# Adding expert outputs into DRAM rows that already hold the residual

## The chip, the cores and the metric

The kernel runs on one core of a Trainium2 chip, as one launch. The metric is device time in microseconds (us): the median of three runs. The engines are called by the profile's names: PE (matrix products), DVE (VectorE), ACT (ScalarE), POOL (GpSimd), SP (SyncE, which only issues DMAs here). Every engine runs its own instruction list in order, and the lists are tied by semaphores.

## The reference, cut to what matters

There are 4 sequences of 512 tokens with 256 features, all float32. Four stages follow each other, and each adds to the residual `x`:

```
x = x + xattn0(layernorm(x), ctx)      # one 16-wide head
x = x + ffn0(layernorm(x))             # 8 experts, 2 per token, relu squared, width 512
x = x + xattn1(layernorm(x), ctx)      # 16 causal heads
x = x + ffn1(layernorm(x))             # 12 experts, 3 per token, exact gelu, width 1024, biases
```

In `ffn0` a token's row is multiplied by its expert's score (zero unless the expert was chosen) before the first product, so the expert's output needs no weight. In `ffn1` the weight multiplies the output: `y = gelu(x @ Wup + bup) @ Wdown + bdown`, and the result is the sum over the three chosen experts of `softmax(top 3 logits) * y`.

## The kernel before

`x` ([128, 16, 256], token t*128+p in row t of partition p) stays in the on-chip memory from start to end. Layer 0 is an attention stage (`DVE` and `PE` loops over two sequences at a time) and an expert stage; layer 1 the same, with one sequence per turn of its attention loop.

**Routing.** `choose` finds the top experts of a sequence's 512 tokens and their one-hot rows; `places` turns the ranks that PE computes (`ranks`) into slots, and POOL's `scatter` writes each token's normalised row once per chosen expert into the DRAM tensor `sorted_x`, 128 rows per indirect DMA. A row carries, behind its 256 features, its token's destination (`R_TOK`), its experts (`R_EXP`) and, in layer 0, their scores (`R_W`). `blocks` cuts the sorted rows into blocks of 256: 23 in layer 0 and 35 in layer 1. In layer 1 `choose` keeps the top logits in `topk`; `blocks(1)` makes the softmax weights of all tokens from them, with one exponential on ACT, and keeps them in `wtop`.

**Experts.** `experts(i)` on each engine runs over the blocks with two sets of buffers. SP loads a block's rows (`xsc`) and its expert's weights. DVE's `set_x` prepares the rows, PE's `turn` transposes them, `up` and `down` are the two products, each with high and low halves of float32 (ACT and DVE split weights and activations). For block j the results leave this way: in layer 0 ACT's `take_y` copies them from the accumulators to `ysb` (L836); in layer 1 DVE's `take_y` adds `bdn` on the way (L1275). DVE's `set_dest` turns the destinations into integers (L1249). POOL's `store` waits for `y_ready` and `dest_ready`, issues two indirect DMAs of 128 rows of 1 KB each (L980) into the DRAM tensor `token_y`, waits until both have landed (`y_stored`, L981) and counts `y_out` up (L982). There is one row in `token_y` per token and chosen expert, so each row is written once. `set_dest(j)`, and in layer 0 `take_y(j)`, wait until the store of block j-2 has been counted. In DVE's step j, `set_dest(j)` is the first instruction, and everything else of DVE stands behind it.

**Gather and combine.** When all stores of a layer are counted, SP loads `token_y` into `gat` with one DMA per sequence (L428), 1 MB each in layer 0 and 1.5 MB in layer 1; in layer 0 the load of the first context tile for the next attention is issued second. DVE's `combine` adds the pieces to `x`: 32 adds of 128x256 in layer 0 (L1325), which stand between the first steps of the next attention's front, and 48 multiply-adds in layer 1 (L1327), at the kernel's end. After each sequence of layer 1 ACT stores 512 KB of `x` to `out` (L953).

Of the kernel before, what the change touches and what calls it, by code (L numbers as in the profile page):

```python
# [36 lines left out]
    [0, P, P, P, P, 8, DH, E1, NB1, P, E1, 2 * NT, BT // P]).tolist()  # L37
# [6 lines left out]
def constants():  # L44
# [13 lines left out]
    for i, k in enumerate((K0, K1)):  # L58
        c[:, C_TOK + i * NT:C_TOK + (i + 1) * NT] = BT + k * (np.arange(NT)[None, :] * P + p[:, None])
# [25 lines left out]
STEPS_ATTN1 = 26  # L85
# [4 lines left out]
def build(nc, A, out):  # L90
    with ExitStack() as ctx:
# [8 lines left out]
        token_y = nc.dram_tensor("token_y", (BT + K1 * B * S, D), F32, kind="Internal").ap()  # L100
# [43 lines left out]
        topk = sb("topk", [P, NT, K1])  # L144
# [5 lines left out]
        wtop = sb("wtop", [P, K1, NT])  # L150
        wsum = sb("wsum", [P, NT])
# [44 lines left out]
        with ExitStack() as scope:  # L196
# [8 lines left out]
            wrow = mb("wrow", [P, BT // P, K0])  # L205
# [4 lines left out]
            bdn = [mb(f"bdn{i}", [P, D]) for i in range(2)]  # L210
            wraw = [mb("wraw_up", [P, 2048]), mb("wraw_down", [P, 2048])]
# [4 lines left out]
        with ExitStack() as scope:  # L216
            gat = scope.enter_context(nc.sbuf_tensor("gat", [P, NT, K1 * D], F32))
# [25 lines left out]
        out_stored = sem("out_stored")  # L243
        route = []
        moe = []
        for i in range(2):
# [7 lines left out]
                "y_ready", "dest_ready", "y_out", "y_stored")})  # L254
# [3 lines left out]
        out_v = out.rearrange("b (t p) d -> p (b t) d", p=P)  # L258
# [66 lines left out]
        def _(sp):  # L325
            def ctx_load(b, place, s):
                sp.dma_start(ctxT[place][:, :, :], A["ctxT"].rearrange("(c p) n -> p c n", p=P)[:, :, bass.ts(b, S)]).then_inc(s, 16)

            for dst, src in loads:
                sp.dma_start(dst, src).then_inc(weights_in, 16)  # L330
# [8 lines left out]
            for e in (E0, E1):  # L339
                zero_rows(sp, e * ROOM, zeroed)  # L340
            for b in range(2, B):

                sp.wait_ge(kv_psum, 2 * (b - 1))
                ctx_load(b, b % 2, (ctx_even, ctx_odd)[b % 2])

            def expert_loads(i):
# [41 lines left out]
                def load_bias(j, par):  # L388
                    if i == 1:
                        e = expert(j)  # L390
                        hold(M["y_ready"], j + 1)
                        sp.dma_start(bdn[par][:, :], A["L1_ffn_bdown"][bass.ds(e, 1)].broadcast_to((P, D))).then_inc(M[("dbias_even", "dbias_odd")[par]], 16)
# [16 lines left out]
                load_down(1, 1)  # L409

# [25 lines left out]
            with sp.Fori(1, B) as b:  # L436
# [4 lines left out]
                ctx_load(b, 0, ctx_in)  # L441
            expert_loads(1)
# [3 lines left out]
        def _(pe):  # L446
# [94 lines left out]
            def experts(i):  # L541
# [4 lines left out]
                PARTS = ((0, 0), (0, 1), (1, 0))  # L546
                pe.nop().then_inc(M["y_psum"], 2)
# [27 lines left out]
                def down(j, par):  # L575
                    pe.wait_ge(M["down_ready"], 2 * j + 2)
                    pe.wait_ge(M["h_ready"], j * CH + (CH + 2))
                    pe.wait_ge(M["y_ready"], j + 1)
# [164 lines left out]
        def _(act):  # L743
# [47 lines left out]
            def experts(i):  # L791
# [73 lines left out]
                if i == 0:  # L865
                    take_y(NB - 2, 1)
                    take_y(NB - 1, 0)
# [18 lines left out]
            def batch(b, last_one=False):  # L886
# [29 lines left out]
                for h in range(NH):  # L916
                    if h < NH - 1:
                        exps(h + 1)
                    take_probs(h)
                    if h % HG == 0 and h:  # L920
# [22 lines left out]
            batch(0)  # L943
            with act.Fori(1, B - 1) as b:
                batch(b)
            batch(B - 1, last_one=True)
            tails(act, 1, range(1, E1, 2))
            act.wait_ge(route[1]["exp_in"], 1)
            act.activation(wtop[:, :, :], wtop[:, :, :], ACT.Exp).then_inc(route[1]["exp_ready"], 1)
# [8 lines left out]
        def _(pool):  # L958
# [10 lines left out]
            def results(i):  # L969
# [4 lines left out]
                def store(t, par):  # L974
# [16 lines left out]
            scatter(0)  # L991
            results(0)
            scatter(1)
            results(1)
# [3 lines left out]
        def _(dve):  # L998
# [33 lines left out]
            def choose(i, b, p, bk):  # L1032
# [22 lines left out]
                for t in range(TB):  # L1055
                    last = dve.max_index(idx8[p][:, t, :], top8[p][:, t, :], lg[:, t, :])
                if i == 1:
                    dve.tensor_copy(topk[:, ts, :], top8[p][:, :, 0:K1])
                chn.link(last)
                dve.tensor_copy(xn[:, ts, R_TOK], con[:, bass.ds(b * TB + (C_TOK + i * NT), TB)])  # L1060
# [15 lines left out]
            def places(i, b, p, bk):  # L1076
# [6 lines left out]

                dve.wait_ge(R["rank_psum"], b + 1)
# [9 lines left out]
            def blocks(i):  # L1094
# [31 lines left out]
                if i == 1:  # L1126

                    for k in range(K):
                        last = dve.tensor_tensor(wtop[:, k, :], topk[:, :, k], topk[:, :, 0], ALU.subtract)
                    last.then_inc(R["exp_in"], 1)  # L1130
# [333 lines left out]
```

## Time and profile before

| what | value |
| --- | --- |
| runs (us) | 1260.93, 1260.55, 1257.79; median 1260.55 |
| profiled execution, first to last instruction | 1257.9 us |
| PE busy | 1052.4 us, 84% |
| DVE busy | 901.6 us, 72% |
| ACT busy | 664.1 us, 53% |
| POOL busy | 217.1 us, 17% |
| expert stage of layer 0 | 175 to 348 us from the start |
| attention of layer 1 | 348 to 769 us |
| expert stage of layer 1 | 769 to 1225 us |
| gather, combine and store at the end | 1225 to 1258 us |

The busy time of an engine is the sum of its instructions. An engine that is busy for most of a stage isn't what bounds the stage unless the waits in the stage also end with it. The profile gives no other time for this execution than its span, so 1257.9 us stands for it; that is 2.65 us under the median of the runs.

### The profile page before, as it was taken

The page shows a single profiled execution, that of the slowest core. Times are in us where ns is not written, and L with a number is a line of the kernel's source. Part 1 is how long each engine was busy: PE and PEld are TensorE (multiplying, and loading weights), DVE is VectorE, ACT ScalarE, POOL GpSimd, SP SyncE. Part 2 cuts the span into 40 slices and gives each one's busy share as a digit, 9 for nine tenths or more (in the row PEclk, how much of TensorE's full clock was granted, in tenths as well). Part 3 has the DMA queues.
Part 4 walks back from the last instruction along what each step waited for, and adds up shares of the span by engine and source line. Part 5 has one row for each costly group of instructions (what it writes and reads, how often), then busy time and mean ns, then how long its engine had stood idle before and what let it go on. Part 6 is the DMA issues. An engine that isn't in the chain of part 4 may idle for free.

```text
span 1257.9 us, 24512 instructions
## 1 busy us (share of the span) xinstructions
PE 1052.4 (84%) x7470; PEld 878.2 (70%) x7470; DVE 901.6 (72%) x2146; ACT 664.1 (53%) x1241; POOL 217.1 (17%) x200
## 2 busy tenths in 40 slices
PE   4959329999759989999998971599999999999970
PEld 2545318999736666666665651599999999999970
DVE  2373729999766756757747644588898898898856
ACT  0525218888626745646645640456656666666630
POOL 0013132333300003003002103012212212212220
PEclk9866659999979999999998995699999999999995
DMA  6001077777340001001000004567767667777727
GB/s 204 21 18 52 15 232 221 233 238 228 125 171 1 1 17 53 1 18 47 4 0 27 27 1 166 191 219 245 235 223 244 235 222 240 239 224 238 237 81 265
DMA packets 117727, 171.66 MB, mean 136 GB/s; under 512 B 14641, under 2 KB 87474, under 8 KB 117682
## 3 DMA queue, kind: packets, MB, share of 16 engines
q1 hardware_dynamic: 102658, 138.18, 34.7%
q0 software_dynamic: 9408, 26.03, 5.7%
q10 hardware_dynamic: 5616, 6.90, 1.6%
q8 instruction: 22, 0.36, 0.1%
q14 instruction: 23, 0.19, 0.0%
HBM read 137.01 MB, written 34.06 MB: 136 GB/s over the span
## 4 chain that ended last, share of the span: by engine, by line
PE 61%; issue 13%; DVE 12%; DMA 7%; POOL 3%; ACT 3%; DVEq 1%; SPq 1%; POOLq 0%; ACTq 0%
PE bank L582 16%; PE bank L569 16%; PE bank L646 8%; PE bank L661 4%; DMA token_y<-ysb,desti 3%; POOL sorted_x L966 3%; PE bank L671 2%; DVE x L1327 2%; PE bank L510 2%; PE bank L452 1%; DVE wup L1224 1%; PE bank L555 1%; PE bank L613 1%; PE bank L491 1%; PE bank L712 1%
## 5 line engine op out<-in xcount | busy, mean ns | idle before, releaser
L569 PE MATMUL bank<-xT,wup 128*128 128x256 f32 x2232 | 280.6, 285 | 8.6 <-DVE xT L1235 8.6
L569 PEld LDWEIGHTS bank<-xT,wup 128*128 128x128 f32 x2232 | 275.0, 192 | 9.9 <-ACT hraw L828 4.1
L582 PE MATMUL bank<-wdn,hid 128*128 128x256 f32 x2232 | 278.9, 284 | 0.6 <-issue 0.6
L582 PEld LDWEIGHTS bank<-wdn,hid 128*128 128x128 f32 x2232 | 268.7, 188 | 0.8 <-issue 0.8
L980 POOL DMA_INDIRECT token_y<-ysb,desti x116 | 139.1, 1199 | 473.1 <-DVE ysb L1275 321.7
L646 PE MATMUL bank<-regA,qT 128*128 128x512 f32 (+3 forms) x512 | 179.3, 473 | 8.0 <-ACT p L897 4.0
L828 ACT ACTIVATE hraw<-bank,bup 128x256 f32<-128x256 f32 x280 | 117.6, 477 | 114.2 <-PE bank L569 114.2
L1365 DVE TENSOR_REDUCE negmax<-bank 128x1 f32<-128x512 f32 (+3 forms) x256 | 117.1, 487 | 77.3 <-PE bank L647 74.0
L966 POOL DMA_INDIRECT sorted_x<-xn,sloti x80 | 77.7, 972 | 533.0 <-DVE sloti L1091 510.5
L897 ACT ACTIVATE p<-bank,negmax 128x512 f32<-128x512 f32 (+3 forms) x256 | 120.7, 526 | 82.8 <-DVE negmax L1365 82.4
L1242 DVE TENSOR_TENSOR hid<-hraw,hid 128x512 fp32r<-128x512 f32 x186 | 128.8, 693 | 6.4
L646 PEld LDWEIGHTS bank<-regA,qT 128*128 128x128 f32 x512 | 79.7, 196 | 61.0 <-issue 41.4
L1230 DVE TENSOR_TENSOR wdn<-wraw_down,wdn 128x1024 fp32r<-128x1024 f32 (+1 forms) x116 | 115.0, 1008 | 7.6 <-ACT wdn L810 7.6
L803 ACT ACTIVATE wup<-wraw_up 128x1024 fp32r<-128x1024 f32 (+1 forms) x116 | 96.3, 883 | 38.2 <-DMA wraw_up<-in_up 38.2
L1224 DVE TENSOR_TENSOR wup<-wraw_up,wup 128x1024 fp32r<-128x1024 f32 (+1 forms) x116 | 112.0, 1006 | 3.2 <-ACT wup L803 3.2
L810 ACT ACTIVATE wdn<-wraw_down 128x1024 fp32r<-128x1024 f32 (+1 forms) x116 | 100.6, 887 | 1.5 <-DMA wraw_down<-in_L_ffn_Wdown 1.5
L1241 DVE CAST hid<-hraw 128x512 fp32r<-128x512 f32 x186 | 79.8, 429 | 29.0 <-ACT hraw L828 26.8
L555 PE MATMUL bank<-con,xsc 128*128 128x128 f32 x232 | 37.0, 283 | 65.5 <-DVE xsc L1263 38.0
L661 PE MATMUL bank<-con,p 128*128 128x128 f32 x640 | 82.6, 275 | 7.6 <-DVE pT L1373 4.5
L661 PEld LDWEIGHTS bank<-con,p 128*128 128x128 f32 x640 | 69.6, 143 | 11.1 <-issue 5.3
L814 ACT ACTIVATE xT<-bank 128x512 fp32r<-128x512 f32 x58 | 34.9, 601 | 79.7 <-PE bank L555 79.7
L555 PEld LDWEIGHTS bank<-con,xsc 128*128 128x128 f32 x232 | 26.5, 143 | 69.9 <-DVE xsc L1263 42.4
(184 smaller groups left out, 1116.1 us busy)
## 6 DMA issues: line engine op xcount, KB each, us to landing
wraw_up<-in_up SPq DMA_DIRECT2D x35, 1024.0 KB, 5.0
wraw_down<-in_L_ffn_Wdown SPq DMA_DIRECT2D x35, 1024.0 KB, 5.7
xsc<-sorted_x SPq DMA_DIRECT2D x58, 264.0 KB, 3.0
wraw_up<-in_up SPq DMA_DIRECT2D x23, 512.0 KB, 4.2
wraw_down<-in_dn SPq DMA_DIRECT2D x23, 512.0 KB, 4.5
gat<-token_y SPq DMA_DIRECT2D x4, 1536.0 KB, 12.0
bdn<-in_L_ffn_bdown SPq DMA_DIRECT2D x35, 128.0 KB
ctxT<-in_ctxT SPq DMA_DIRECT2D x8, 512.0 KB, 3.8
```

Of the source, the lines that this page charges most:

```text
L569: last = pe.matmul(bank[1 + ch][:, m * BT:(m + 1) * BT], wup[par][:, w, c * L["H"] + h * P:c * L["H"] + (h + 1) * P], xT[par][:, v, c * BT ...
L582: last = pe.matmul(bank[5 + par][:, t * D:(t + 1) * D], hid[par][:, v, h * BT + t * P:h * BT + (t + 1) * P], wdn[par][:, w, h * D:(h + 1) ...
L646: pe.matmul(bank[part][:, at:at + w], qT1[:, c, q * P:(q + 1) * P], kz[:, h, 0:w], start=True, stop=False)
L661: last = pe.transpose(bank[3 + min(k, 2)][:, at + (q - k) * P:at + (q - k + 1) * P], src, ident)
L828: last = act.activation(hraw[ch % 2][:, m * BT:(m + 1) * BT], bank[1 + ch][:, m * BT:(m + 1) * BT], ACT.Gelu, bias=bup[par][:, h:h + 1])
L897: last = act.activation(p1[:, h % 2, QOFF[q]:QOFF[q] + w], bank[part][:, at:at + w], ACT.Exp, bias=negmax[:, h % 2, q:q + 1])
L966: pool.indirect_dma_start(sorted_x, bass.IndirectOffsetOnAxis(sloti[:, k, t:t + 1].bitcast(U32), 0), xn[:, t, :], None).then_inc(R["scatte ...
L980: pool.indirect_dma_start(token_y, bass.IndirectOffsetOnAxis(desti[par][:, r:r + 1].bitcast(U32), 0), ysb[par][:, r * D:(r + 1) * D], None ...
L1224: dve.tensor_tensor(wup[par][:, 1, cols], raw(i, 0, par)[:, cols], wup[par][:, 0, cols].bitcast(F32), ALU.subtract).then_inc(M["up_ready"], 1)
L1230: dve.tensor_tensor(wdn[par][:, 1, cols], raw(i, 1, par)[:, cols], wdn[par][:, 0, cols].bitcast(F32), ALU.subtract).then_inc(M["down_ready ...
L1242: dve.tensor_tensor(hid[par][:, 1, cols], hraw[ch % 2][:, :], hid[par][:, 0, cols].bitcast(F32), ALU.subtract).then_inc(M["h_ready"], 1)
L1365: last = dve.tensor_reduce(negmax[:, h % 2, q:q + 1], bank[part][:, at:at + w], AX.X, ALU.max, negate=True)
```

## The change

The stores of the expert results become DMAs that add to their destination rows (`compute_op=ALU.add`). In layer 0 the destination is a new DRAM tensor `x_sum`, into which SP has stored `x` after the attention; in layer 1 it is the output itself, into which SP has stored `x` after the second attention. Both have 256 spare rows ahead, which SP sets to zero and which take what the padding of the blocks gives. A destination is now the token's row, the same for every expert. After layer 0 SP loads `x_sum` back into `x`, 512 KB per sequence in place of 1 MB; after layer 1 nothing is loaded. `gat`, `token_y`, `topk`, `combine` and ACT's stores of the output go.

The weights of layer 1 must now multiply the expert outputs ahead of the store. They are made per sequence: a subtraction in `choose`, an exponential on ACT in the following turn of the attention loop (`weights`), and a sum, a reciprocal and a product in `places`, which write them into the row (`R_W`). `set_x` picks the weight of the block's expert, `set_dest` copies it to `wtok`, and ACT's new `weigh_y` multiplies both halves of `ysb` by it, between the `y_added` of DVE's `take_y` and `y_ready`. It stands in ACT's step j ahead of the second piece of `hidden`, for block j-1.

```diff
# SP
+            sp.dma_start(out[0:BT, :].rearrange("(p r) d -> p r d", p=P), zeros[:, :, 0:D]).then_inc(out_stored, 16)
+            sp.dma_start(x_sum[0:BT, :].rearrange("(p r) d -> p r d", p=P), zeros[:, :, 0:D]).then_inc(sum_stored, 16)
...
+            for b in range(B):
+                sp.wait_ge(x_mid, b + 1)
+                sp.dma_start(x_sum_v[:, b * TB:(b + 1) * TB, :], x[:, b * TB:(b + 1) * TB, :]).then_inc(sum_stored, 16)
...
                 load_x(2, 0)
                 load_up(2, 0)
                 load_down(1, 1)
+                if i == 1:
+                    sp.wait_ge(x_final, B)
+                    store_x(B - 1)
...
+                if i == 1:
+                    return
                 sp.wait_ge(M["y_out"], NB + 2)
                 for b in range(B):
-                    sp.dma_start(gat[:, b * TB:(b + 1) * TB, 0:L["K"] * D],
-                                 token_y[BT + b * S * L["K"]:BT + (b + 1) * S * L["K"], :].rearrange(
-                                     "(t p k) d -> p t (k d)", p=P, k=L["K"])).then_inc(R[f"gathered{b}"], 16)
-                    if i == 0 and b == 0:
+                    sp.dma_start(x[:, b * TB:(b + 1) * TB, :], x_sum_v[:, b * TB:(b + 1) * TB, :]).then_inc(R[f"gathered{b}"], 16)
+                    if b == 0:
                         ctx_load(0, 0, ctx_in)
...
                 ctx_load(b, 0, ctx_in)
+                sp.wait_ge(x_final, b)
+                sp.sem_inc(sp_turn, 1)
+                store_x(b + (-1))
# ACT
+                def weigh_y(j, par):
+
+                    act.wait_ge(M["y_added"], j + 3)
+                    act.wait_ge(M["dest_ready"], j + 1)
+                    for t in range(BT // P):
+                        last = act.activation(ysb[par][:, t * D:(t + 1) * D], ysb[par][:, t * D:(t + 1) * D], ACT.Copy,
+                                              scale=wtok[par][:, t:t + 1])
+                    last.then_inc(M["y_ready"], 1)
...
+                        if i == 1 and ch == 1 and taken:
+                            weigh_y(j + (-1), 1 - par)
                         hidden(j + 1, n, 1 - par, ch)
...
+            def weights(b):
+                act.wait_ge(route[1]["exp_in"], b + 1)
+                act.activation(wtop[:, :, :], wtop[:, :, :], ACT.Exp).then_inc(route[1]["exp_ready"], 1)
...
-            for b in range(B):
-                act.wait_ge(route[1]["combined"], (b + 1) * TB)
-                act.dma_start(out_v[:, b * TB:(b + 1) * TB, :], x[:, b * TB:(b + 1) * TB, :]).then_inc(out_stored, 16)
-            act.wait_ge(out_stored, 16 * B)
# POOL
-                        pool.indirect_dma_start(token_y, bass.IndirectOffsetOnAxis(desti[par][:, r:r + 1].bitcast(U32), 0),
-                                                ysb[par][:, r * D:(r + 1) * D], None).then_inc(M["y_stored"], 16)
+                        to = bass.IndirectOffsetOnAxis(desti[par][:, r:r + 1].bitcast(U32), 0)
+                        ys = ysb[par][:, r * D:(r + 1) * D]
+                        pool.indirect_dma_start((x_sum, out)[i], to, ys, None, compute_op=ALU.add).then_inc(M["y_stored"], 16)
# DVE: choose, places
                 if i == 1:
-                    dve.tensor_copy(topk[:, ts, :], top8[p][:, :, 0:K1])
+                    dve.tensor_tensor(wtop[:, :, :], top8[p][:, :, 0:K1], top8[p][:, :, 0:1].broadcast_to((P, TB, K1)),
+                                      ALU.subtract).then_inc(R["exp_in"], 1)
...
+                if i == 1:
+                    dve.wait_ge(R["exp_ready"], b + 1)
+                    dve.sem_inc(dve_turn, 1)
+                    chn.link(dve.tensor_reduce(wsum[:, :], wtop[:, :, :], AX.X, ALU.add))
+                    chn.link(dve.reciprocal(wsum[:, :], wsum[:, :]))
+                    chn.link(dve.tensor_tensor(xn[:, ts, R_W:R_W + K1], wtop[:, :, :],
+                                               wsum[:, :].unsqueeze(2).broadcast_to((P, TB, K1)), ALU.mult))
                 dve.wait_ge(R["rank_psum"], b + 1)
# DVE: experts
+                    if i == 1:
+                        dve.tensor_copy(wtok[par][:, :], wnext[par][:, :])
                     dve.tensor_copy(desti[par][:, :], destf[par][:, :]).then_inc(M["dest_ready"], 1)
...
-                    last = dve.tensor_tensor(destf[par][:, :], mine[:, :, 1], xsc[par][:, :, R_TOK], ALU.add)
+                    dve.tensor_copy(destf[par][:, :], xsc[par][:, :, R_TOK])
...
-                        chn.link(last)
-                        dve.scalar_tensor_tensor(destf[par][:, :], mine[:, :, 2], 2.0, destf[par][:, :], ALU.mult,
-                                                 ALU.add).then_inc(M["x_set"], 1)
+                        chn.link(dve.tensor_tensor(wrow[:, :, :], mine[:, :, :], xsc[par][:, :, R_W:R_W + K1], ALU.mult))
+                        dve.tensor_reduce(wnext[par][:, :], wrow[:, :, :], AX.X, ALU.add).then_inc(M["x_set"], 1)
```

`load_bias` and PE's `down` wait for `y_added` in layer 1 where they waited for `y_ready`.

## Rows read from the trace of the kernel before

**Rows 1.** Stretches: start:end, length, busy per engine (instructions), clock, DMA share, GB/s.

```profile
205.00:325.00 120.00, 112.45 (x922) 108.82 (x921) 114.47 (x268) 97.40 (x178) 39.81 (x36) 1.00 0.77 234
830.00:1208.00 378.00, 378.00 (x3196) 378.00 (x3196) 337.62 (x572) 235.87 (x415) 82.75 (x64) 1.00 0.71 230
```

**Rows 2.** Timeline of the kernel's end: start us, us, instruction, [idle before, releaser].

```profile
1215.57 0.96 POOL L980 DMA_INDIRECT token_y<-ysb,desti  x1 [8.48 <-DVE desti L1249]
...
1219.61 0.69 DVE L1275 TENSOR_TENSOR ysb<-bank,bdn 128x512 f32<-128x512 f32 x1 [4.93 <-PE bank L582]
1221.19 0.96 POOL L980 DMA_INDIRECT token_y<-ysb,desti  x1 [3.40 <-DVE ysb L1275]
...
1231.42 23.09 DVE L1327 SCALAR_TENSOR_TENSOR x<-gat,wtop,x 128x256 f32<-128x256 f32 x48 [11.11 <-DMA gat<-token_y]
```

**Rows 3.** Chain of waits at the end: start us, us, what.

```profile
1222.46 2.40 DMA token_y<-ysb,desti
1224.92 6.47 DMA gat<-token_y
```

**Rows 4.** Timeline of POOL in layer 0: first DMA of six of the stores.

```profile
253.45 1.42 POOL L980 DMA_INDIRECT token_y<-ysb,desti  x1 [4.58 <-DVE desti L1249]
...
260.13 0.96 POOL L980 DMA_INDIRECT token_y<-ysb,desti  x1 [4.00 <-DVE desti L1249]
...
266.94 1.41 POOL L980 DMA_INDIRECT token_y<-ysb,desti  x1 [4.58 <-DVE desti L1249]
...
327.53 0.96 POOL L980 DMA_INDIRECT token_y<-ysb,desti  x1 [3.91 <-DVE desti L1249]
...
339.09 0.96 POOL L980 DMA_INDIRECT token_y<-ysb,desti  x1 [3.26 <-ACT ysb L836]
...
343.85 0.95 POOL L980 DMA_INDIRECT token_y<-ysb,desti  x1 [2.54 <-issue]
```

**Rows 5.** Chain of waits in layer 0, 255 to 285 us.

```profile
255.17 3.86 DMA token_y<-ysb,desti
```

**Rows 6.** Line L980, the two DMAs between 259 and 265 us.

```profile
DMA to landing us min/median/max: 2.7/3.1/3.5
```

**Rows 7.** DMA of 205 to 325 us: a queue's packets, MB, share; an issue's size, landing.

```profile
q0 software_dynamic: 1728, 4.72, 10.6%
...
xsc<-sorted_x SPq DMA_DIRECT2D x17, 264.0 KB, 2.9
```

**Rows 8.** Timeline between the layers.

```profile
352.88 3.27 DVE L1325 TENSOR_TENSOR x<-x,gat 128x256 f32<-128x256 f32 x8 [12.38 <-DMA gat<-token_y]
354.46 5.15 PE L613 MATMUL bank<-ctxT,wk 128*128 128x512 f32 x8 [13.29 <-DMA ctxT<-in_ctxT]
...
373.06 1.68 DVE L1365 TENSOR_REDUCE negmax<-bank 128x1 f32<-128x512 f32 x4
```

**Rows 9.** Chain of waits between the layers.

```profile
348.00 6.42 DMA ctxT<-in_ctxT
```

**Rows 10.** Timeline of routing after the last sequence of layer 1.

```profile
780.25 0.25 DVE L1134 RECIPROCAL wsum<-wsum 128x16 f32<-128x16 f32 x1
```

**Rows 11.** Timeline of one step of layer 1's experts.

```profile
1013.49 0.16 DVE L1249 CAST desti<-destf 128x2 int32<-128x2 f32 x1
...
1014.75 0.84 ACT L828 ACTIVATE hraw<-bank,bup 128x256 f32<-128x256 f32 x2 [3.30 <-PE bank L569]
...
1015.49 2.01 ACT L803 ACTIVATE wup<-wraw_up 128x1024 fp32r<-128x1024 f32 x2
1015.63 0.43 DVE L1241 CAST hid<-hraw 128x512 fp32r<-128x512 f32 x1 [0.88 <-ACT hraw L828]
1015.69 1.19 POOL L980 DMA_INDIRECT token_y<-ysb,desti  x1 [8.75 <-DVE ysb L1275]
...
1017.19 1.56 POOL L980 DMA_INDIRECT token_y<-ysb,desti  x1 [0.30 <-issue]
...
1018.69 0.60 PE L555 MATMUL bank<-con,xsc 128*128 128x128 f32 x4
```

More of the change, by code:

```diff
@@ L57, in constants @@
     c[:, C_PLACE:C_TOK] = ROOM * np.arange(E1)[None, :]
-    for i, k in enumerate((K0, K1)):
-        c[:, C_TOK + i * NT:C_TOK + (i + 1) * NT] = BT + k * (np.arange(NT)[None, :] * P + p[:, None])
+    c[:, C_TOK:C_SPARE] = BT + np.arange(NT)[None, :] * P + p[:, None]
     c[:, C_SPARE:C_END] = BT // P * p[:, None] + np.arange(BT // P)[None, :]
@@ L99, in build @@
         sorted_x = nc.dram_tensor("sorted_x", (E1 * ROOM + BT, RW), F32, kind="Internal").ap()
-        token_y = nc.dram_tensor("token_y", (BT + K1 * B * S, D), F32, kind="Internal").ap()
+        x_sum = nc.dram_tensor("x_sum", (BT + B * S, D), F32, kind="Internal").ap()
+        x_sum_v = x_sum[BT:BT + B * S, :].rearrange("(t p) d -> p t d", p=P)
         con = sb("con", [P, C_END])
@@ L204, in build @@
             mine = mb("mine", [P, BT // P, K1])
-            wrow = mb("wrow", [P, BT // P, K0])
+            wrow = mb("wrow", [P, BT // P, K1])
+            wtok = [mb(f"wtok{i}", [P, BT // P]) for i in range(2)]
             destf = [mb(f"destf{i}", [P, BT // P]) for i in range(2)]
@@ L210, in build @@
             bdn = [mb(f"bdn{i}", [P, D]) for i in range(2)]
+            wnext = [mb(f"wnext{i}", [P, BT // P]) for i in range(2)]
             wraw = [mb("wraw_up", [P, 2048]), mb("wraw_down", [P, 2048])]
@@ L390, in load_bias @@
                         e = expert(j)
-                        hold(M["y_ready"], j + 1)
+                        hold(M["y_added"], j + 1)
                         sp.dma_start(bdn[par][:, :], A["L1_ffn_bdown"][bass.ds(e, 1)].broadcast_to((P, D))).then_inc(M[("dbias_even", "dbias_odd")[par]], 16)
@@ L546, in experts @@
                 PARTS = ((0, 0), (0, 1), (1, 0))
+                taken = M["y_added" if i == 1 else "y_ready"]
                 pe.nop().then_inc(M["y_psum"], 2)
@@ L577, in down @@
                     pe.wait_ge(M["h_ready"], j * CH + (CH + 2))
-                    pe.wait_ge(M["y_ready"], j + 1)
+                    pe.wait_ge(taken, j + 1)
                     for t in range(2):
@@ L864, in experts @@
                 step(NB - 2, (NB - 1) // 2, 1, more=False)
-                if i == 0:
-                    take_y(NB - 2, 1)
-                    take_y(NB - 1, 0)
+                for j in (NB - 2, NB - 1):
+                    (weigh_y if i == 1 else take_y)(j, j % 2)
             tails(act, 0, range(1, E0, 2))
@@ L919, in batch @@
                     take_probs(h)
+                    if h == 0 and not first:
+                        weights(b + (-1))
                     if h % HG == 0 and h:
@@ L942, in _ @@
             front_queries(0)
-            batch(0)
+            batch(0, first=True)
             with act.Fori(1, B - 1) as b:
@@ L1125, in blocks @@
                 chn.link(dve.tensor_scalar(owner[:, 0:NB], owner[:, 0:NB], 1.0, None, ALU.add))
[L1126 to L1130, printed above, removed]
-                    dve.wait_ge(R["exp_ready"], 1)
-                    chn.link(dve.tensor_tensor(wsum[:, :], wtop[:, 0, :], wtop[:, 1, :], ALU.add))
-                    chn.link(dve.tensor_tensor(wsum[:, :], wsum[:, :], wtop[:, 2, :], ALU.add))
-                    chn.link(dve.reciprocal(wsum[:, :], wsum[:, :]))
-                    chn.link(dve.tensor_tensor(wtop[:, :, :], wtop[:, :, :], wsum[:, :].unsqueeze(1).broadcast_to((P, K1, NT)), ALU.mult))
-                else:
+                if i == 0:
                     dve.tensor_copy(place[:, :], con[:, C_PLACE:C_TOK])
@@ L1313, in experts @@
                 take_y(NB - 1, (NB - 1) // 2, 0)
-            def combine(i, batches):
-                L, R = LAYERS[i], route[i]
-                K = L["K"]
-                for t in range(batches[0] * TB, (batches[-1] + 1) * TB):
-                    if t % TB == 0:
-                        dve.wait_ge(R[f"gathered{t // TB}"], 16)
-                    for k in range(K):
-                        g = gat[:, t, k * D:(k + 1) * D]
-                        if i == 0:
-                            last = dve.tensor_tensor(x[:, t, :], x[:, t, :], g, ALU.add)
-                        else:
-                            last = dve.scalar_tensor_tensor(x[:, t, :], g, wtop[:, k, t:t + 1], x[:, t, :], ALU.mult, ALU.add)
-                        if k < K - 1:
-                            chn.link(last)
-                    last.then_inc(R["combined"], 1)
-                dve.wait_ge(R["combined"], t + 1)
             blocks(0)
@@ L1418, in batch @@
                     places(1, b, 0, 7)
-            combine(0, range(1))
+            dve.wait_ge(route[0]["gathered0"], 16)
             norm_stats(1, tile_of(0))
@@ L1425, in _ @@
             front_keys(range(HG))
-            combine(0, range(1, 2))
             front_values(0)
-            combine(0, range(2, B))
+            for b in range(1, B):
+                dve.wait_ge(route[0][f"gathered{b}"], 16)
             batch(0, first=True)
@@ L1436, in _ @@
             experts(1)
-            combine(1, range(B))
 def kernel(**inputs):
@@ L1459 @@
     aps = {k: nc.dram_tensor(f"in_{k}", v.shape, mb.dt.from_np(v.dtype), kind="ExternalInput").ap() for k, v in a.items()}
[L1460 removed]
+    out = nc.dram_tensor("out_0", (BT + B * S, D), F32, kind="ExternalOutput").ap()
     build(nc, aps, out)
     r = run(nc, [{f"in_{k}": v for k, v in a.items()}], core_ids=[0])
[L1463 removed]
+    return r.results[0]["out_0"][BT:].reshape(B, S, D)
```

41 lines of the change are left out of this document (22 added, 19 removed).

## The prediction

> **What bounds the kernel now.** I read the chain of waits first, then the timeline at its seams, then each stretch by engine. Layer 1's expert stage is bound by PE, which is busy for all of 830 to 1208 us, 32 blocks of 11.8 us [rows 1]. Behind it nothing runs on PE: the last store lands at 1222.46 + 2.40 = 1224.86 [rows 3], the gather takes 6.47 us, and 48 multiply-adds take 23.09 us [rows 2]; with the last 512 KB of output the span ends at 1257.9, 33.0 us after the last store. That is the part that the change aims at.
>
> In layer 0's expert stage the chain goes through DVE and, in every second block, through a store: the second DMA, issued at 255.17, lands 3.86 us later [rows 5], at 259.03, and DVE's next step starts at once. DVE is busy 114.47 of 120 us there [rows 1]. POOL is busy only 39.81 us by its instructions, but it holds its list until each store has landed, so its cycle is nearly full. In the stores at 253.45 and 260.13 [rows 4] the long one takes 259.03 - 253.45 = 5.6 us from first issue to landing, and the next begins 260.13 - 259.03 = 1.1 us after that: its interval, 6.7 us, has no gap. The short one issues its second DMA about 1.3 us after its first and lands 3.5 us later [rows 6], so 4.8 us, and with the same 1.1 us it would allow the next store after 5.9 us; that comes after 6.8 us (266.94 - 260.13), set by DVE. So a store that lands d us later costs about d - 0.1 in each long interval and, above 0.95, d - 0.95 in each short one. This is the argument against the change: what it removes stands once, at two seams, and what it makes slower stands 23 times in a queue without slack.
>
> **The change part by part.** All sums are made against the profiled span, 1257.9 us; the median of the runs is 2.65 us over it, and I add that at the end.
>
> *The price d of adding in the store.* No row shows an accumulating DMA. From below it is 0, a plain store. From above I take a read of the destination that ends before the write begins: the block's row load of 264 KB, about the store's size, takes 2.9 us under the same load [rows 7], so d = 3. In between: the software queue holds 10.6% of 16 engines over 120 us for 36 DMAs, 0.106 * 120 / 36 = 0.35 us per DMA [rows 7]. If adding only doubles what each of the two DMAs moves, d = 0.7. But a DMA that lands 2.40 us after its issue in the quiet tail [rows 3] lands after 3.86 us among weight loads [rows 5]; 1.5 us of that is standing in line with others, and the more pieces it has the longer it stands. I take a third of it on top, d = 1.2. It is nearest to the doubled transfer, since nothing in the rows says that reads and adds must alternate one by one.
>
> The trace moves 128 KB in a landing of 2.40 us of which 0.35 us is transfer [rows 3, 7]. The Trainium skill's page "Collectives: The Full Stack" (section "The bandwidth ceiling: the fold count and why AG ≠ RS ≠ AR") holds that a DMA's add is itself free and that the price is the second source read, which about halves the rate. By it d would be 0.7 and the time 1236, the first rival below; a page's figure for a ring of cores is no row of this kernel, so the sum doesn't lean on it.
>
> *Layer 0's stores.* There are 23, of which the first 20 follow the pattern of two: 10 long intervals at d - 0.1 = 1.1 us give 11.0, 9 short ones at d - 0.95 = 0.25 give 2.3. The next three go as the loads and DVE's work run out: two intervals from 327.53 to 339.09, 11.56 us, in which the stores alone would need 5.9 and 4.76 (slack about 0.9, taken as 1.0), then 343.85 - 339.09 = 4.76 without slack [rows 4], and then the last landing. With d = 1.2 that is 2.4 - 1.0 = 1.4, and 1.2 twice, 3.8. Together +17.
>
> *Between the layers.* PE waits 13.29 us for the context tile, which lands 6.42 us after its issue behind 1 MB of gather [rows 8, 9]. The gather's first MB had landed at 352.88, the tile at 354.4; with 512 KB ahead of the tile in place of 1 MB I let it land where 1 MB landed, 1.6 us earlier. Then DVE loses its 32 adds, 16 of which (6.4 us, at 0.40 each by the 3.27 us of 8) stand right before the first maxima of the attention at 373.06 [rows 8]. Without them the keys, values, norm and queries of PE set the start: PE began at 354.46 and its first scores stood at 370.1, 3 us before DVE came to them. So the gain is 1.6 + 3 = 4.6, less 0.4 because the four maxima, taken in one go before, would now wait for PE piece by piece: -4.2. Loading the other three sequences (1.5 MB, about 7 us at 234 GB/s) is hidden under PE's front, which takes 15 us.
>
> *Routing in layer 1.* Sum, reciprocal and product in `places` take 0.20 to 0.29 us each with their links (the reciprocal took 0.25 [rows 10]), 0.7 us. The subtraction replaces a copy, +0.1. In three sequences they stand in DVE's list ahead of the next maxima, for which ACT and PE wait: +2.4. In the last one POOL's scatter waits for them; part is hidden under the ranks that PE computes meanwhile, but ACT may have to load the exponential's table first: +0.6. What leaves `blocks(1)` was hidden under 12 scatters of 1.27 us each, and gives nothing. If ACT's exponential were late, DVE would hold the whole attention; it is asked for before ACT's slot for it comes, in the loop. Extra DMAs of 512 KB (`x_sum` at 70 and 133 us, the output rows during the attention, where DMA is idle) cost nothing; the last one goes between layer 1's first weight loads, +0.3. Together +3.3.
>
> *Layer 1's steps.* DVE gets one small instruction more and a copy, 0.3 us, in front of a wait for ACT of 0.88 us [rows 11]. ACT gets two activations of 128x256 (0.84 us, as two cost in L828 [rows 11]) in front of the second hidden piece; ACT is busy 235.87 of 378 us [rows 1] and waits for PE's transposes next. The store begins later: now at 1015.69; then after two weight splits of ACT that end at 1017.5 [rows 11], then 0.84 for the product and the 0.95 that now lies between DVE's `ysb` and POOL's first DMA (1220.3 to 1221.2 in [rows 2]), at 1019.3. Its second DMA comes 1.5 us later (1017.19 - 1015.69) and lands after 3.9 + 1.2: 1025.9, plus 0.1 for the count. DVE's next step wants it at 1013.49 + 11.83 = 1025.3. It is 0.7 late, which the wait of 0.88 swallows, and PE's transposes (1018.69) stand over 4 us behind the rows that DVE prepares right after 1013.49 [rows 11]. So 0, but this cover is thin: a store in layer 1 costs nothing up to d of about 3.3, where DVE's round (1.25 to `take_y`, then the splits, 0.84, 0.95, 1.5 and 3.9 + d) reaches 11.8 us.
>
> *The end.* The last `take_y` ends at 1220.3 [rows 2]; `weigh_y` adds 0.9 to 1.0. The store before it moves from 1215.57 to 1216.6 and lands 1.27 + 2.40 + 1.2 later; POOL is free 1.1 us after that, at 1222.6. The last store needs 1.27 + 2.40 + 1.2 = 4.9 and ends the kernel at 1227.4: -30.5.
>
> Sum: +17.0 - 4.2 + 3.3 + 0 - 30.5 = -14.4, so a span of 1243.5 and a median of 1246.
>
> **The rivals.** (A) *Adding is nearly free, d about 0.7 or less.* For it: the transfer is 0.35 us of a landing of 2.4 to 3.9. Layer 0 then costs 6.0 + 0 + 1.8 = 7.8, the end gives -31.3, the rest is as above: 1236. With d = 0 it is 1228. Against it: the store is in a loaded queue.
>
> (B) *Layer 0's stores eat the gain and more.* One mechanism: read, add and write follow each other row by row, or POOL takes longer to issue. At d = 3 layer 0 costs 29.0 + 18.5 for the pattern and 5.0 + 6.0 at its end = 58.5, the end of the kernel gives -26.9: 1257.9 + 58.5 - 26.9 - 4.2 + 3.3 = 1288.6, a median of 1291. It decides from d = 1.8, where the sum is zero; for it speaks that two intervals of POOL have a slack of 0.1 and 0.9 only; against it, that no row shows a queue that handles its rows one by one: 128 of them land within 2.40 us [rows 3]. From d = 3.3 layer 1 would slow as well, 34 steps at d - 3.3.
>
> (C) *Layer 1's stall isn't swallowed.* If DVE's 0.7 us shows in the period of its 34 steps, +17 (0.5 each): 1263, about no change. Against it: DVE has 337.62 busy of 378 us, with PE 4 us behind [rows 1, 11].
>
> (D) *The change does not do what it says.* Adds to one token row by different experts could have to be kept apart further; they already are, since POOL waits for each landing. No time of its own.
>
> **How the numbers follow.** The forecast (d from 0.95 to 1.6) 0.38, A 0.26, no net gain (d about 1.8, or C) 0.09, B 0.27. Changes under 0.3% (4 us) can't be told from none. Of the forecast's and A's 0.64 nearly all lies under 1257; so faster 0.63, same 0.09, slower 0.28. The range holds d from 0.2 to 2.7, 1230 to 1284. The forecast's own range is 1240 to 1256.
>
> **What would show it.** In the changed trace the landing of the stores in layer 0 against 3.86 and 3.5 gives d directly, the interval of POOL's stores there against 6.7 and 6.8 the cost; the interval should equal issue, landing and 1.1. PE should have no gap in 830 to 1208 and a period of 11.83; a DVE wait for the count at `set_dest` of under 0.9 us. The first scores of the attention should come about 4 us nearer to the last store of layer 0. Behind the last landing nothing should be left. The forecast falls if d is outside 0.95 to 1.6, or if layer 1's period grows.

## The result, and the profile after

The kernel became slower: 1281.05 us (median of 4 runs, 1277.05 to 1292.33) against 1260.47 us before, a ratio of 1.0189 with a 95% interval of 1.0144 to 1.0235. The forecast was 1246. The profiled execution has a span of 1278.0 us against 1257.9, so it took 20.1 us more. First, both stages by engine (columns as in [rows 1]):

```profile
205.00:325.00 120.00, 95.90 (x731) 93.67 (x730) 92.20 (x211) 77.50 (x140) 48.32 (x29) 0.91 0.77 185
900.00:1200.00 300.00, 300.00 (x2513) 300.00 (x2511) 269.90 (x503) 205.46 (x375) 103.05 (x50) 1.00 0.83 232
```

In layer 1's stage PE still has no gap. In layer 0's stage it has fallen from 112.45 to 95.90 us of 120, DVE from 114.47 to 92.20 [rows 1], and the granted clock from 1.00 to 0.91. PE waited. For what, the chain of waits there shows (first fence), beside POOL's timeline (second):

```profile
237.67 1.59 issue
239.26 4.42 DMA x_sum<-ysb,desti
...
245.27 1.90 issue
247.17 6.39 DMA x_sum<-ysb,desti
253.56 0.02 issue
```

```profile
237.42 1.54 POOL L1006 DMA_INDIRECT x_sum<-ysb,desti  x1 [3.92 <-DVE desti L1279]
239.26 1.58 POOL L1006 DMA_INDIRECT x_sum<-ysb,desti  x1 [0.30 <-issue]
...
245.02 1.85 POOL L1006 DMA_INDIRECT x_sum<-ysb,desti  x1 [4.18 <-DVE desti L1279]
247.17 2.06 POOL L1006 DMA_INDIRECT x_sum<-ysb,desti  x1 [0.30 <-issue]
...
254.64 1.54 POOL L1006 DMA_INDIRECT x_sum<-ysb,desti  x1 [5.41 <-DVE desti L1279]
```

Before, only every second store stood on the chain; now 20 of the 23 do. The short one lasts from 237.42 to 243.68 (6.3 us, was 4.0), the long one from 245.02 to 253.56 (8.5, was 5.6), and the next store begins 1.1 to 1.3 us after a landing. In three places it begins 1.7 to 2.3 us after it, and there the chain goes through PE. The first fence is a step at full clock, the second the first of these places:

```profile
238.69 3.12 PE L595 MATMUL bank<-wdn,hid 128*128 128x256 f32 x24
```

```profile
222.35 1.11 PE L568 MATMUL bank<-con,xsc 128*128 128x128 f32 x4 [3.96 <-DVE xsc L1293]
223.11 4.90 PE L595 MATMUL bank<-wdn,hid 128*128 128x256 f32 x24
...
228.05 0.60 ACT L849 ACTIVATE ysb<-bank 128x512 f32<-128x512 f32 x1 [0.73 <-PE bank L595]
...
229.60 1.54 POOL L1006 DMA_INDIRECT x_sum<-ysb,desti  x1 [4.69 <-ACT ysb L849]
```

```profile
222.30:226.50 4.20, 4.15 (x20) 4.15 (x21) 4.17 (x8) 2.97 (x6) 2.31 (x2) 0.50 0.52 55
```

While PE waits 3.96 us for its rows, its granted clock falls from 1.00 to 0.50 (from 2.4 to 1.2 GHz) and stays there from 220.3 to 227.2 us (third fence, columns as in [rows 1]). 24 matmuls take 4.90 us in place of 3.12, and the store waits for their result. The same happens at 254.5 and 288.6 us, and the three stores begin 1.7 us later in all than the usual 1.3 after a landing would have let them. That is what the clock costs in this stage.

The pair of intervals shown takes 17.2 us where [rows 4] have 13.5; over the first 19 intervals the long ones are 9.0 us on average (were 6.7) and the short ones 7.8 (were 6.8). The queue's packets, their MB and share in 205 to 325 us (first fence), and DVE's wait there (us, times, longest):

```profile
q0 software_dynamic: 4032, 3.67, 24.8%
```

```profile
DVE desti L1279 <- POOLq L1008: 22.3, 14, 3.5
```

The two spans compared piece by piece, between rows of both traces. "Before" and "after" are the lengths of the piece, in us; the differences are taken before rounding:

| Piece | Before | After | Difference | Predicted |
|---|---|---|---|---|
| start to layer 0's first store | 199.2 | 195.2 | -4.0 | 0 |
| to the first load behind its last landing | 148.4 | 188.2 | +39.8 | +17 |
| to the first exponential of the attention | 26.3 | 24.2 | -2.1 | -4.2 |
| attention, to the last sequence's first scatter | 395.5 | 397.1 | +1.6 | +3.0 |
| to the last `take_y` | 450.3 | 460.9 | +10.6 | +0.3 |
| to the end | 38.3 | 12.4 | -25.8 | -30.5 |

The change adds only DMAs of SP to the first piece, and that piece took 195.3 to 198.6 us in the traces of the experiments below, with and without those DMAs. So its -4.0 is scatter, and the kernel was lucky by it. The other five add up to +24.1.

The end does what it was meant to do; this is its timeline. The gather and the 23.09 us of combining [rows 2] are gone. Behind the last store one more record of POOL follows, a DRAIN, the last instruction of its list but for semaphores (second fence: ns min/median/max, start):

```profile
1265.58 0.69 DVE L1304 TENSOR_TENSOR ysb<-bank,bdn 128x512 f32<-128x512 f32 x1 [5.33 <-PE bank L595]
1266.30 0.91 ACT L856 ACTIVATE ysb<-ysb,wtok 128x256 f32<-128x256 f32 x2 [5.26 <-DVE ysb L1304]
1268.74 1.54 POOL L1006 DMA_INDIRECT out<-ysb,desti  x1 [3.35 <-issue]
1270.58 1.55 POOL L1006 DMA_INDIRECT out<-ysb,desti  x1 [0.30 <-issue]
```

```profile
L90 POOLq DRAIN  x1: 3335/3335/3335, 1274.5 to 1274.5; - x1
```

Two things in the piece before it were not in the prediction. One is at the start of layer 1's experts, in the timeline:

```profile
848.60 0.57 SPq L328 DMA_DIRECT2D out<-x  x1
855.67 0.17 DVE L1278 COPY wtok<-wnext 128x2 f32<-128x2 f32 x1 [6.67 <-POOLq L996]
856.53 1.11 PE L568 MATMUL bank<-con,xsc 128*128 128x128 f32 x4 [4.17 <-DVE wnext L1297]
```

DVE's first `set_dest` waits 6.67 us for L996, where POOL gives the first two counts of `y_out`. The new `pool.wait_ge(out_stored, ...)` stands ahead of them in POOL's list, and the last sequence's rows of `x`, issued at 848.60, take 6.89 us to land among the weight loads. The other is in the chain of waits, blocks of 48 matmuls, before (first fence) and after (second):

```profile
912.80 5.70 PE bank L582 x48
918.49 5.69 PE bank L569 x48
```

```profile
1218.19 5.76 PE bank L595 x48
1223.95 5.76 PE bank L582 x48
```

Each is 1% longer at a granted clock of 1.00, and so is every such block between 900 and 1180 us (5.69 to 5.71 before, 5.75 to 5.76 after): 11.95 us per step in place of 11.83, about 4 us over 34 steps.

### The profile page after: what moved, and what is told of

It is laid out like the page before. It is cut to its first block, busy times and chain, and to the rows that moved or that the text cites. A ratio compares the mean times of both kernels' runs of the same rounds, so it can differ in the third digit from the quotient of the medians.

```text
span 1278.0 us, 24646 instructions
## 1 busy us (share of the span) xinstructions
PE 1058.2 (83%) x7470; PEld 887.8 (69%) x7470; DVE 876.1 (69%) x2141; ACT 693.6 (54%) x1314; POOL 299.4 (23%) x200
## 4 chain that ended last, share of the span: by engine, by line
PE 65%; DMA 11%; DVE 8%; issue 8%; ACT 3%; POOL 3%; SPq 1%; DVEq 0%; POOLq 0%; ACTq 0%
PE bank L595 17%; PE bank L582 15%; PE bank L659 10%; DMA x_sum<-ysb,desti 8%; PE bank L674 5%; PE bank L684 3%; POOL sorted_x L990 2%; PE bank L522 2%; PE bank L464 2%; PE bank L568 2%; PE bank L626 1%; PE bank L725 1%; PE bank L646 1%; PE bank L633 1%; PE bank L660 1%
## 5 line engine op out<-in xcount | busy, mean ns | idle before, releaser
L582 PE MATMUL bank<-xT,wup 128*128 128x256 f32 x2232 | 283.5, 287 | 8.1 <-DVE xT L1263 8.1
L595 PE MATMUL bank<-wdn,hid 128*128 128x256 f32 x2232 | 289.2, 290 | 0.8 <-issue 0.8
L582 PEld LDWEIGHTS bank<-xT,wup 128*128 128x128 f32 x2232 | 277.8, 196 | 9.3 <-DVE xT L1263 4.0
L595 PEld LDWEIGHTS bank<-wdn,hid 128*128 128x128 f32 x2232 | 279.1, 197 | 1.2 <-issue 1.2
L1006 POOL DMA_INDIRECT out<-ysb,desti x70 | 141.3, 2018 | 311.3 <-ACT ysb L856 280.8
L1006 POOL DMA_INDIRECT x_sum<-ysb,desti x46 | 80.2, 1743 | 132.3 <-DVE desti L1279 104.1
```

The lines of the kernel that those rows point to most:

```text
L582: last = pe.matmul(bank[1 + ch][:, m * BT:(m + 1) * BT], wup[par][:, w, c * L["H"] + h * P:c * L["H"] + (h + 1) * P], xT[par][:, v, c * BT ...
L595: last = pe.matmul(bank[5 + par][:, t * D:(t + 1) * D], hid[par][:, v, h * BT + t * P:h * BT + (t + 1) * P], wdn[par][:, w, h * D:(h + 1) ...
L1006: pool.indirect_dma_start((x_sum, out)[i], to, ys, None, compute_op=ALU.add).then_inc(M["y_stored"], 16)
```

## Experiments

Theory T going in: the 40 us of layer 0 are the price of an adding store in a POOL queue without slack. Its rivals were that something else of the change slows that stage (R1), that adding is dear only because the same rows are written again by later blocks (R2), and that layer 1's +10.6 us has its cause in the stores too (R3). Against each ratio stands the kernel before, run on the same chip: 1257.51 us for the first four kernels, 1259.26 for the next four, 1259.15 for the last.

**Layer 0's stores plain.** The changed kernel, with one argument left out in layer 0 (the sum is then left out, so this is no kernel to use):

```
-pool.indirect_dma_start((x_sum, out)[i], to, ys, None, compute_op=ALU.add)
+pool.indirect_dma_start((x_sum, out)[i], to, ys, None)   # i == 0
```

> The changed kernel with layer 0's stores plain writes into the same rows of x_sum (the adding is left out there, so the sum isn't computed); all else as changed. Theory 1 (adding in a store of layer 0 costs some 1.5 to 3 us, and POOL's serial stores pass it on): the stage from first store to last landing falls from 188 back to about 148 us, the time from 1281 to about 1242. Theory 2 (the stage is longer for another reason, such as the extra traffic or the moved waits): the stage stays above 170 us, the time above 1262.

Measured: 1236.89 us, ratio 0.9838 (0.9815 to 0.9862). Timeline, from the first store to the first load:

```profile
196.90 1.27 POOL L1007 DMA_INDIRECT x_sum<-ysb,desti  x1 [26.43 <-DVE desti L1282]
...
344.50 0.39 SPq L439 DMA_DIRECT2D x<-x_sum  x1
```

The stage takes 147.6 us, as before the change (148.4). R1 falls: all of that stage's loss is in the adding.

**The count given early.** Layer 1's first counts are given ahead of the wait:

```
 def results(i):
...
+    if i == 1:
+        pool.wait_ge(out_stored, 16 * (B + 1))     # behind the sem_inc of y_out
...
-pool.wait_ge(out_stored, 16 * (B + 1))
 results(1)
```

> The changed kernel with one edit: in layer 1 POOL first gives the initial count of y_out and only then waits for the stores of x. Theory 1 (DVE's first set_dest of layer 1 stands 6.7 us behind that wait, and PE behind DVE): the DVE wait goes, the fill of the pipeline shortens by about 6 us, the time by 4 to 6. Theory 2 (the first weight loads set the fill anyway): the wait is replaced by one for weights, gain under 2 us.

Measured: 1277.88 us, ratio 1.0169 (1.0147 to 1.0191). Timeline of the same place:

```profile
850.71 0.57 SPq L328 DMA_DIRECT2D out<-x  x1
...
851.02 0.16 DVE L1279 COPY wtok<-wnext 128x2 f32<-128x2 f32 x1
```

DVE no longer waits, and the stretch from the last sequence's first scatter to the second copy of `wtok` falls from 61.1 to 53.5 us. The mechanism is shown. Its worth is read from the piece up to the last `take_y`: 458.4 to 460.9 us in the three traces with the late count (the changed kernel, the first experiment and the half of the adding below), 452.7 to 454.3 in the five with the early one and the changed kernel's slower blocks, so about 6 us. The total doesn't show it: 1.0169 against 1.0189 lies inside the intervals.

**A hybrid.** Layer 0 as before the change (plain stores to `token_y`, gather, combine), layer 1 as changed, and the early count:

```
+if i == 0:
+    pool.indirect_dma_start(token_y, to, ys, None)
+else:
+    pool.indirect_dma_start(out, to, ys, None, compute_op=ALU.add)
...
-dve.wait_ge(route[0]["gathered0"], 16)
+combine(range(1))
```

> Layer 0 as before (one row per token and expert, gather and 32 adds), layer 1 as changed, with the early count of the run beside it. Theory 1 (the loss is layer 0's, the gain layer 1's tail): 1260.5 - 26 (tail) + 4.6 (layer 1's steps) + 2 (routing) = about 1241. Theory 2 (adding stores also cost elsewhere, or the tail's gain depends on layer 0's form): 1250 or more.

Measured: 1237.44 us, ratio 0.9838 (0.9822 to 0.9855). So the end's gain needs no adding store in layer 0. The hybrid is level with the first experiment, which loads the sum in place of gathering but lacks the early count: the one weighs up the other. From the first load to the first exponential the seven traces that gather take 26.3 to 27.6 us and the four that load the sum 23.1 to 24.2, so the change gains about 3 us at the seam. The hybrid's blocks of 48 matmuls still take 5.76 us.

**Before, with an adding store.** The kernel before, whose 23 stores of layer 0 add into rows of `token_y`, each written once, that 17 DMAs of SP have zeroed during the first attention:

```
-pool.indirect_dma_start(token_y, to, ys, None)
+pool.indirect_dma_start(token_y, to, ys, None, compute_op=ALU.add)   # i == 0
```

> The kernel before with layer 0's stores made adding ones, into token_y, whose rows SP has zeroed ahead, so each row is still touched once; 17 zeroing DMAs of 256 KB come during the first attention. Theory 1 (the price is that of an adding DMA as such): the stage from first store to last landing goes from 148 to about 188 us, the time to about 1300. Theory 2 (the price comes from rows that other blocks have just written): the stage stays below 165 us, the time near 1270.

Measured: 1299.01 us, ratio 1.0344 (1.0318 to 1.0371). Timeline, from first store to gather:

```profile
198.64 2.06 POOL L985 DMA_INDIRECT token_y<-ysb,desti  x1 [26.15 <-DVE desti L1256]
...
388.97 0.37 SPq L430 DMA_DIRECT2D gat<-token_y  x1
```

190.3 us against 148.4, with token rows that nobody else writes. R2 falls. The price is the adding DMA's own, and the rest of the change plays no part in it. Its blocks in layer 1 take 5.69 us: the 1% is not there.

**Half of the adding.** Only the first of each layer 0 store's two DMAs adds; the other overwrites its rows (the sums are left incomplete):

> The changed kernel, in layer 0 only the first of a store's two DMAs adds; the second is plain (half of the sum is left out). Our account of a quiet adding store: 0.6 us more to issue each DMA, 0.7 us more transfer for each. If the whole of d were the landing of the second DMA, half would give nearly all of the gain of plain stores (1242); if it is issue time and backlog of both, the stage lasts 148 + about 15 to 20 us and the time is 1253 to 1262.

Measured: 1246.84 us, ratio 0.9907 (0.989 to 0.9923). POOL's timeline:

```profile
254.00 2.04 POOL L1009 DMA_INDIRECT x_sum<-ysb,desti  x1 [4.38 <-DVE desti L1282]
256.34 1.19 POOL L1007 DMA_INDIRECT x_sum<-ysb,desti  x1 [0.30 <-issue]
...
260.48 1.57 POOL L1009 DMA_INDIRECT x_sum<-ysb,desti  x1 [2.95 <-DVE desti L1282]
262.36 0.98 POOL L1007 DMA_INDIRECT x_sum<-ysb,desti  x1 [0.30 <-issue]
```

The stage takes 152.2 us, +4.6 over the first experiment, and not the 15 to 20 that T expected. The pair of intervals is 267.71 - 254.00 = 13.7 us against 13.5. On average over the first stores, from first issue to second landing, the long one takes 5.4 us, as with plain stores (5.4), and the short one 5.8 in place of 3.8; with both DMAs adding they take 7.9 and 6.3. So this half of the adding has two fifths of the whole price (2.1 of 5.0 us a pair), and nearly all of that falls on the short store, which has 1.6 us of slack. The cost isn't proportional to the number of adding DMAs; what counts is issue plus landing in series, beyond the slack. The time is 10 us over the first experiment's, more than these 4.6: of the 9.4 us between the two spans, 1.7 lie ahead of the first store and 3.1 behind the first load, in pieces that the two kernels share. The other half, only the second DMA adding, was not tried.

**Layer 1's stores plain.** The hybrid without the add in layer 1 (its sum is then left out):

> The hybrid with layer 1's stores plain (the adding is left out there). PE's step in layer 1 is 11.95 us in every kernel with the new layer 1 and 11.83 in every one with the old. Theory 1 (the adding DMAs' traffic slows PE's reads): the step returns to 11.83, 4 us; with 3 to 4 us less for the last two stores the time is 1230. Theory 2 (it is not the traffic): the step stays 11.95, the time 1234.

Measured: 1237.61 us, ratio 0.9834 (0.9817 to 0.985), no gain over the hybrid. So the add is free in layer 1's steps, where 11.83 us have room for it. The block of 48 matmuls stays at 5.76 us, and the piece up to the last `take_y` takes 453.1 us against the hybrid's 453.7: R3 falls. The 3 to 4 us that the plain stores were to give at the end didn't come, for POOL's DRAIN behind the last of them is longer than behind an adding one:

```profile
L91 POOLq DRAIN  x1: 5790/5790/5790, 1228.9 to 1228.9; - x1
```

**Without `weigh_y`, and with a shift.** Two further tries at the 1%. In one, ACT gives the count without its two products (the weights are left out). In the other, 32 unused bytes per partition are put ahead of `x`.

> The hybrid without the two activations of weigh_y (the weights of layer 1 are left out); its waits stay. Theory 3 (ACT's extra reads and writes slow PE): PE's step is 11.83. Theory 1 or 2: it stays 11.95. The store begins 0.9 us earlier, so DVE's wait at set_dest (0.5 to 0.8 us now) goes; the time falls by the 1 to 2 us of the tail only, to 1235 or 1236, if that wait is covered, and by more if it isn't.

> The hybrid with one unused tensor of 32 bytes a partition allocated early, so that everything behind it stands 32 bytes further. In the kernel before, the expert weights and activations start at 32 modulo 64 bytes, in the changed one and the hybrid at 0. Theory 2 (the place of the tiles in memory sets PE's step): the step returns to 11.83 and the time to 1233. Theory 1 (traffic of the adding stores) or 3 (ACT's reads for the weights): 11.95, 1237.

Measured: 1238.44 us, ratio 0.984 (0.9823 to 0.9856), and 1237.73 us, ratio 0.9823 (0.9803 to 0.9843). Both still have 5.76 us per block. Neither ACT's work nor this shift explains it.

**Every tile at its old address.** The hybrid, with `wtok` and `wnext` moved ahead of `x` and 224 unused bytes beside them, so that all other tiles of the expert stage stand at the very addresses of the kernel before:

```
+wtok = [sb(f"wtok{i}", [P, BT // P]) for i in range(2)]
+wnext = [sb(f"wnext{i}", [P, BT // P]) for i in range(2)]
+shift = sb("shift", [P, 56])
...
-wtok = [mb(f"wtok{i}", [P, BT // P]) for i in range(2)]
...
-wnext = [mb(f"wnext{i}", [P, BT // P]) for i in range(2)]
```

> The hybrid with its small new tensors moved and 224 unused bytes a partition added, so that every tile of the expert stages stands at exactly the address that it has in the kernel before. Theory 2 (places in memory, not only modulo 64 bytes, set PE's step in layer 1): 11.83 us, the time 1233. If the step stays at 11.95, places, the adding, and the weighing are all excluded, and its cause stays open; the time is then 1237.

Measured: 1234.32 us, ratio 0.9808 (0.9784 to 0.9831), the best time here. Chain of waits:

```profile
912.55 5.70 PE bank L597 x48
918.25 5.69 PE bank L584 x48
```

The work is the hybrid's, and the blocks are back at 5.70. The 1% comes from where the tiles stand. The change had moved `xT` from 81760 to 81344 and `wup` from 153824 to 153536 bytes, and their distance from 72064 to 72192. The shift by 32 bytes kept that distance and didn't help, which speaks for distances between tiles; which of them matters, or whether a place does, is open. The 3 us that it gives in the median lie within the intervals; the duration of a block does not.

## Why the prediction was wrong, by its steps

It named the right place of danger and put the wrong price on it. That 1281 lies inside its range of 1230 to 1284 is owed to an upper end for d = 2.7 with nothing else wrong. In fact d was 2.5 among the weight loads, and several other terms missed as well.

- **The price d: this step failed.** The prediction took 1.2 us, a doubled transfer plus a third of the standing in line. Over the first 20 stores, from first issue to second landing, the long ones grew from 5.5 to 7.9 us and the short ones from 3.8 to 6.3: d = 2.5 for both. In the quiet tail a DMA lands after 3.8 us against 2.40 [rows 3]; with the longer issuing a quiet store takes 5.5 against 3.7 us, d = 1.9, above the break-even of 1.8 that the prediction gave. Two of its terms were too small. POOL's issuing grew from 0.96 to 1.42 us [rows 4] to 1.54 to 2.06, twice in series; the prediction left it at its old length in the forecast and named it only under rival B. And the transfer tripled: 4032 packets are 144 per DMA in 28 DMAs, where 1728 were 48 in 36 [rows 7], and a DMA takes 0.248 * 120 / 28 = 1.06 us of 16 engines, where 0.35 was measured. It is so in a quiet queue too. The last store of layer 1, before (first fence, 1221 to 1226 us, with 5 packets of another queue) and after (second, 1268 to 1275 us):

```profile
DMA packets 101, 0.28 MB, mean 56 GB/s; under 512 B 32, under 2 KB 32, under 8 KB 101
q0 software_dynamic: 96, 0.26, 14.8%
```

```profile
DMA packets 288, 0.26 MB, mean 37 GB/s; under 512 B 32, under 2 KB 288, under 8 KB 288
q0 software_dynamic: 288, 0.26, 32.4%
```

  The bytes are the same. The packets of over 2 KB are gone, and three times as many smaller ones take three times as long: 0.148 * 5 / 2 = 0.37 us per DMA before, 0.324 * 7 / 2 = 1.13 after. The long store's second landing among the weight loads took 6.39 us against 3.86 [rows 5]. The Trainium skill's page "Collectives: The Full Stack" (section "The bandwidth ceiling: the fold count and why AG ≠ RS ≠ AR") charges the add one more source read, half the rate, for a ring of cores. This trace disagrees for rows of 1 KB: a third of the rate, and that count has no issuing in it.
- **Layer 0's slack: one reading was wrong.** The 3.5 us that the prediction took from [rows 6] for the short store's second landing is the first DMA's. The second's is this (line L980, from 261.2 us on):

```profile
DMA to landing us min/median/max: 2.7/2.7/2.7
```

  So the short store took 4.0 us and not 4.8, and its slack was about 1.6 us and not 0.95. This made the forecast for the short intervals too dear.
- **Layer 0's sum: the rule held, its input didn't.** The rule was interval = issue + landing + 1.1 us: 6.3 + 1.1 = 7.4 against 7.6 measured, 8.5 + 1.1 = 9.6 against 9.6. Over the first 20 stores, 10 long intervals are 2.3 us longer each and 9 short ones 1.0: +32.2, where the forecast had 13.3; 1.7 of it are the three stores held up by PE's clock, for which no term stood. The last three intervals take 22.0 us where they took 16.3, +5.7, and the last landing +1.9, together 7.6 where the forecast had 3.8. That makes the 39.8. This is the second of rival B's mechanisms, that POOL takes longer to issue, with a longer landing beside it, at a price between the forecast's and B's d = 3. The plain stores of the first experiment and the adding ones in the kernel before show it from both sides.
- **The seam: half.** -2.1, not -4.2. The tile lands 6.23 us after its issue with 512 KB ahead of it, 6.42 with 1 MB [rows 9], so the 1.6 us for the shorter queue did not come. Over all traces the seam gained about 3 us, near the sum's other part (3 less 0.4), for the adds that left. The lines of the chain after:

```profile
379.62 3.68 DMA x_sum<-ysb,desti
...
383.81 6.23 DMA ctxT<-in_ctxT
```

- **Routing: roughly.** +1.6 for the attention, +3.0 forecast.
- **Layer 1's start: a missed wait.** The prediction priced the last rows of `x` as a load on the DMA (+0.3) and looked at what it delays. It did not ask which counts stand behind POOL's new wait. That is about 6 of the +10.6.
- **Layer 1's steps: the waits came as forecast, the blocks didn't.** DVE's wait for the count was to be under 0.9 us and swallowed. It is 0.88 in the step shown, up to 1.8 in others, and PE stays busy throughout; rival C did not occur:

```profile
1216.26 0.90 ACT L856 ACTIVATE ysb<-ysb,wtok 128x256 f32<-128x256 f32 x2
...
1219.95 2.50 POOL L1006 DMA_INDIRECT out<-ysb,desti  x1 [0.30 <-issue]
...
1225.17 0.17 DVE L1278 COPY wtok<-wnext 128x2 f32<-128x2 f32 x1 [0.88 <-POOLq L1008]
```

  But the period grew from 11.83 to 11.95 us by the tiles' addresses, +4, for which no term stood.
- **The end: 4.7 us too much.** The last DMA is issued 5.0 us after `take_y` begins, 0.7 later than counted, since both stores take longer. Then 7.4 us pass to the end of the span where 3.6 were counted: 3.8 to the landing, and then POOL's DRAIN of 3.33 us, for which no term stood. "Behind the last landing nothing should be left" was wrong. Why the DRAIN takes that long is open.

The sum with the measured prices is +39.8 - 2.1 + 1.6 + 10.6 - 25.8 = +24.1, and -4.0 of scatter ahead of it. With layer 0's 39.8 in place of 17, and all else as forecast, the sum would have been -14.4 - 17 + 39.8 = +8.4: this one term decides the sign, and the missed wait, the addresses and the DRAIN make up most of the rest.

## What to carry to other kernels

An edit that makes each DMA of a queue dearer is priced from the queue's cycle (issue, landing, release), not from its busy share: POOL was busy 39.81 of 120 us [rows 1] and had no slack. The same adding store cost 40 us in a stage of 6.8 us intervals and nothing in one of 11.8, so it is worth taking where the slack is, and only there. When a wait is put into a queue, list the counts that stand behind it, and compare the addresses of the tiles when buffers have come or gone, before a loss is put down to the work.

## What the runs showed of the hardware

- An adding indirect DMA of 128 rows of 1 KB: POOL 1.54 to 2.06 us to issue in layer 0, up to 2.5 in layer 1, against 0.95 to 1.56 plain; 144 packets, none over 2 KB, against 48, two thirds of them over 2 KB; 1.1 us of 16 engines against 0.35 to 0.37; landing 3.7 to 3.8 us quiet against 2.4. Means, from the page's groups of the changed kernel:

```profile
L1006 POOL DMA_INDIRECT out<-ysb,desti x70 | 141.3, 2018 | 311.3 <-ACT ysb L856 280.8
...
L1006 POOL DMA_INDIRECT x_sum<-ysb,desti x46 | 80.2, 1743 | 132.3 <-DVE desti L1279 104.1
```

- It makes no difference to that price whether the rows are shared between blocks or each written once (188.2 and 190.3 us for the stage).
- The same 48 matmuls took 5.69 to 5.70 us or 5.75 to 5.76 us at a granted clock of 1.00, by the addresses of the tiles alone.
- With PE idle a fifth of 120 us, its granted clock was 0.91 on average: three times, in a wait of PE of 3.6 to 4.0 us, it fell to 0.50 and stood there for 6.8 us, and 24 matmuls took 4.9 to 5.3 us in place of 3.1. With PE busy 111.25 of 120 us (half of the adding) it stayed at 1.00. Of the stage's 39.8 us this was 1.7.
- POOL's DRAIN behind its last store takes 3.33 us where that store adds (eight traces) and 5.79 us where it is plain (three traces, of which in the kernel before and its variant the gather runs beside it). From the last store's second issue to the end of the span this makes 7.1 to 7.4 us with adding stores and 8.5 in the one kernel that ends with plain ones.
